# A three-part network on eight cores: order of the layer-norm work, and where the first norm is made

### Which function is being tuned?

```python
# weights of a convolution: sign of (w - mean of w over in-channels and taps)
w0 = w - jnp.mean(w, axis=(1, 2, 3), keepdims=True)
bw = jnp.sign(w0)

def layernorm(x, g, b, eps=1e-05):
    m = x.mean(-1, keepdims=True)
    v = jnp.var(x, axis=-1, keepdims=True)
    return (x - m) * jax.lax.rsqrt(v + eps) * g + b

def forward(x, ...):                     # x: tokens, normed once without gain and bias
    for l in range(2):
        for j in range(2):
            i = l * 2 + j
            h = layernorm(x, ln_a_g[i], ln_a_b[i])
            x = x + nsa(h, Wq[i], Wk[i], Wv[i], Wg[i], Wo[i])   # own, selected and compressed blocks
        h = layernorm(x, ln_f_g[l], ln_f_b[l])
        h = h @ W1[l] + b1[l]
        h = jnp.where(h > 0, h, 0.01 * h)
        x = x + h @ W2[l] + b2[l]
    return x

t = to_tokens(conv_block(x))
t = t + forward(ln(t))
t = t + experts(ln(t))
```

### Which lines change?

- The sum of the convolution weights over taps moves from nine accumulating matmuls to one VectorE reduction per convolution and one matmul. The second image is loaded on SyncE's queue, ahead of the second convolution's weights. ScalarE rounds the identity matrices first.
- Both images' first norms get buffers of their own. The first attention norm of image 0 is made in the convolutions' block, and no longer behind the barrier.
- The norm's bias is no longer added to the token rows by VectorE. It is added on the transposed rows, by the ScalarE copy and the VectorE subtraction that read the bank anyway.
- VectorE does the pieces first in a step. Sums and mean of a norm stand before `unit_max`, the rest right behind it.
- GpSimd does a norm's gain and power one product earlier in `local_scores`, and ahead of the first weighted tile after a feed-forward block.
- TensorE and ScalarE do the second gather of a step ahead of `scores_t` and of `probabilities` and `hot_keys`.

```diff
@@ convolutions, GpSimd
-                for b in range(BATCH):
+                for b in range(BATCH + 1):
+                    if b == BATCH:
+                        pool.wait_ge(st.loads["w_loaded"], 16 * W_DMAS)
+                        pool.wait_ge(centred, 1)
+                        g.tensor_tensor(ln[b].xg[:], ln[b].xc[:], st.ln_gb[:, 0:1, :].to_broadcast([P, TILES, D]), ALU.mult).then_inc(gained, 1)
                     pool.wait_ge(ln_var, b + 1)
-                    inverse_deviation(nc, st, ln).then_inc(pow_ready, 1)
+                    inverse_deviation(nc, st, ln[b]).then_inc(pow_ready, 1)
@@ convolutions, TensorE
-                    pe.wait_ge(w_in[c], 16)
-                    for t in range(TAPS * TAPS):
-                        last = mm(ps_sum[c][:, 0:CH], ones[:], w_raw[0:CH, c, t, :],
-                                  start=t == 0, stop=t == TAPS * TAPS - 1)
-                    last.then_inc(w_summed, 1)
+                    pe.wait_ge(w_reduced, c + 1)
+                    mm(ps_sum[c][:, 0:CH], ones[:], w_part[:, c, :], start=True, stop=True).then_inc(w_summed, 1)
@@ convolutions, VectorE
+                    dve.wait_ge(w_in[c], 16)
+                    v.tensor_reduce(w_part[:, c, :], w_raw[0:CH, c, :, :].rearrange("p t o -> p o t"), X_AXIS, ALU.add).then_inc(w_reduced, 1)
                     dve.wait_ge(w_summed, c + 1)
...
-                    layer_norm(nc, chain, tok[b][:], ln).then_inc(ln_var, 1)
-                    dve.wait_ge(pow_ready, b + 2)
-                    normalised(nc, st.x[b][:], ln).then_inc(x_ready, 1)
-                dve.wait_ge(x_ready, BATCH)
+                    layer_norm(nc, chain, tok[b][:], ln[b]).then_inc(ln_var, 1)
+                dve.wait_ge(pow_ready, 2)
+                normalised(nc, st.x[0][:], ln[0]).then_inc(x_ready, 1)
+                dve.wait_ge(x_ready, 1)
+                layer_norm(nc, chain, st.x[0][:], ln[2], centred=centred).then_inc(ln_var, 1)
+                dve.wait_ge(pow_ready, 3)
+                normalised(nc, st.x[1][:], ln[1]).then_inc(x_ready, 1)
+                dve.wait_ge(gained, 1)
+                dve.wait_ge(pow_ready, 4)
+                normalised_with_gain(nc, st.h[:], ln[2]).then_inc(h_done, 1)
@@ attention, GpSimd, local_scores and weighted_values
-                        if i == CENTRED_AT + 1 and gi % GROUPS == GROUPS - 1:
+                        if i == CENTRED_AT and gi % GROUPS == GROUPS - 1:
...
+                    if has_ffn(gi - 1) and gi + 2 < GIS:
+                        attention_deviation((gi - 1) // GROUPS + BATCH)
                     if units_after:
                         pool.wait_ge(m["local_ready"], (gi + 2) * (BLK + 1))
                     for j in range(0, TILES, 1 if units_after else 2):
                         r = j % BLK
-                        if j == SUMS[FFN_CENTRED_AT][0] + 1 and has_ffn(gi - 1) and gi + 2 < GIS:
-                            attention_deviation((gi - 1) // GROUPS + BATCH)
@@ attention, ScalarE, piece and step
                     elif p.kind in "hF":
                         c0 = int(p.which) * CHUNK
-                        copy(hs[:, c0:c0 + CHUNK], ps[:, :]).then_inc(copied, 1)
+                        nc.scalar.activation(hs[:, c0:c0 + CHUNK], ps[:, :], ACT.Identity, bias=ln_shift(p)).then_inc(copied, 1)
...
+                    if three:
+                        keep_selected(*three, 1)
                     if one:
                         probabilities(*one)
                         hot_keys(*one)
                     if k == 4 and gi:
                         softmax_exps(gi - 1, (gi - 1) % GROUPS)
-                    if three:
-                        keep_selected(*three, 1)
@@ attention, TensorE, step
+                    if three:
+                        gather(*three, 1)
                     if one:
                         scores_t(*one, follows(one))
-                    if three:
-                        gather(*three, 1)
@@ attention, VectorE
                     dve.wait_ge(m["gained"], it)
-                    chain(normalised_with_gain(nc, ln.hn[:], ln))
-                    return tt(h[:], ln.hn[:], gb[:, 1, :].unsqueeze(1).to_broadcast([P, TILES, D]), ALU.add)
+                    return normalised_with_gain(nc, h[:], ln)
...
+                    if p.kind in "hF":
+                        v.scalar_tensor_tensor(out=dst, in0=src, scalar=ln_shift(p)[D:, :], in1=first.bitcast(F32),
+                                               op0=ALU.add, op1=ALU.subtract).then_inc(free, 1)
+                        return
                     tt(dst, src, first.bitcast(F32), ALU.subtract).then_inc(free, 1)
@@ attention, VectorE, step
+                    for p in at_step(gi, k - 1):
+                        piece(p)
                     if k < UNITS:
                         unit_max(gi, gi % GROUPS, k)
+                    for p in at_step(gi, k - 1):
+                        if normed(p):
+                            centre(st.x[image_of(p.gi)][:], [1, 2])
...
                     if three:
                         selected_products(*three, 0)
-                    for p in at_step(gi, k - 1):
-                        piece(p)
                     if three:
                         selected_products(*three, 1)
```

More of the change, by code:

```diff
@@ L120, in __init__ @@
         self.xc = sb(f"ln_centred_{tag}", [P, TILES, D], F32)
-        if tag != "conv":
+        if not tag.startswith("conv"):
             self.xg = sb(f"ln_gained_{tag}", [P, TILES, D], F32)
@@ L140, in conv_phase @@
         ones = sb("conv_ones", [CH, P], F32)
+        w_part = sb("conv_w_row_sums", [CH, 2, CH], F32)
         par = sb("bn_params", [P, 2, 5], F32)
@@ L149, in conv_phase @@
         tok = [sb(f"tokens{b}", [P, TILES, D], F32) for b in range(BATCH)]
-        ln = LnBuffers(sb, "conv")
+        ln = [LnBuffers(sb, f"conv{b}") for b in range(BATCH)] + [LnBuffers(sb, "first")]
         ps_1 = [st.bank[4 * b:4 * b + 2] for b in range(BATCH)]
@@ L162, in conv_phase @@
         cleared = sem("pads_cleared")
+        w_reduced = sem("weight_rows_summed")
         w_summed = sem("weights_summed")
@@ L180, in conv_phase @@
         x_ready = sem("x_ready")
+        centred = sem("first_rows_centred")
+        gained = sem("first_rows_gained")
+        h_done = sem("first_h_ready")
         t_out = sem("tokens_stored")
@@ L190, in valid, with load_image @@
             return ps[:, 0:n * PADW].rearrange("p (y x) -> p y x", x=PADW)[:, :, 0:IMG_W]
+        def load_image(eng, b):
+            for lo, row, first in ((0, 2, 0), (CH, 0, IMG_H // 2 - 2)):
+                eng.dma_start(img[b][lo:lo + CH, row:row + 18, :], io["x"][b][:, first:first + 18, :]).then_inc(img_in[b], 16)
         with nc.Block() as block:
@@ L195, in _, with weights @@
             def _(sp):
-                for c in range(2):
+                def weights(c):
                     sp.dma_start(w_raw[:, c, :, :], io["conv_w"][:, c, :].rearrange("p (t o) -> p t o", o=CH)).then_inc(w_in[c], 16)
-                    if c == 0:
-                        sp.dma_start(par[:], io["conv_params"]).then_inc(par_in, 16)
+                weights(0)
+                sp.dma_start(par[:], io["conv_params"]).then_inc(par_in, 16)
+                load_image(sp, 1)
+                weights(1)
                 load_layer(sp, io, st, 0)
                 load_ffn(sp, io, st, 0)
+                sp.dma_start(st.ln_cols[:], io["ln_cols"]).then_inc(st.loads["cols_loaded"], 16)
                 sp.wait_ge(rows_clear, 1)
@@ L243, in _ @@
                     g.memset(st.rank[:, e:e + 1], float(EXPERTS - e))
-                for b in range(BATCH):
+                for b in range(BATCH + 1):
[3 more added lines that the diff above has]
+                        g.tensor_tensor(ln[b].xg[:], ln[b].xc[:], st.ln_gb[:, 0:1, :].to_broadcast([P, TILES, D]), ALU.mult).then_inc(gained, 1)
                     pool.wait_ge(ln_var, b + 1)
-                    inverse_deviation(nc, st, ln).then_inc(pow_ready, 1)
+                    inverse_deviation(nc, st, ln[b]).then_inc(pow_ready, 1)
             @block.scalar
             def _(act):
-                for b in range(BATCH):
-                    for lo, row, first in ((0, 2, 0), (CH, 0, IMG_H // 2 - 2)):
-                        act.dma_start(img[b][lo:lo + CH, row:row + 18, :], io["x"][b][:, first:first + 18, :]).then_inc(img_in[b], 16)
+                load_image(act, 0)
+                act.wait_ge(made, 2)
+                nc.scalar.activation(st.ident_r[:], st.ident_f[:], ACT.Copy).then_inc(rounded, 1)
+                nc.scalar.activation(st.minus_ident_r[:], st.ident_f[:], ACT.Copy, scale=-1.0).then_inc(rounded, 1)
                 def image_signs(b):
@@ L266, in _ @@
                         image_signs(1)
-                act.wait_ge(made, 2)
-                nc.scalar.activation(st.ident_r[:], st.ident_f[:], ACT.Copy).then_inc(rounded, 1)
```

(56 more changed lines are left out.)

### What does the profiler show before the change?

One profiled execution on the slowest core, in us unless ns is written; L12 is line 12 of the kernel. 1 busy time (PEld: TensorE's weight loads), 2 busy tenths in 40 slices (PEclk: granted clock), 3 DMA queues, 4 the chain that ended last, 5 costly groups with the idle time before them and its releaser, 6 DMA issues. The chain is left out here.

```text
span 1232.5 us, 22681 instructions; the slowest of 8 cores (1212.7 to 1232.5 us)
## 1 busy us (share of the span) xinstructions
PE 1063.7 (86%) x7580; PEld 906.7 (74%) x7580; DVE 868.7 (70%) x1585; ACT 809.0 (66%) x2522; POOL 654.8 (53%) x801
## 2 busy tenths in 40 slices
PE   6389999999999998789977999999999979717998
PEld 5278888888888887679877888888888868614543
DVE  3443877787778678776776677877886785886754
ACT  3357788868877886467854886688777855603553
POOL 2241574857577667453847556665766674541000
PEclk9678999989999999888988999899999998957999
DMA  3032122303220322012210332032203220000000
GB/s 81 23 83 55 31 63 68 71 9 84 46 57 6 91 70 49 1 38 59 68 28 1 87 76 50 3 88 51 52 8 86 68 73 1 10 0 18 4 6 9
DMA packets 39346, 54.52 MB, mean 44 GB/s; under 512 B 11136, under 2 KB 28992, under 8 KB 39104
## 3 DMA queue, kind: packets, MB, share of 16 engines
q1 hardware_dynamic: 38912, 52.48, 18.2%
q10 hardware_dynamic: 320, 0.59, 0.2%
HBM read 5.84 MB, written 1.05 MB: 6 GB/s over the span
## 5 line engine op out<-in xcount | busy, mean ns | idle before, releaser
L1129 PE MATMUL bank<-kv_part,pick 128*128 128x256 f32 x1536 | 248.5, 299 | 0.7 <-ACT pick L901 0.7
L1293 DVE TENSOR_TENSOR k_selected<-bank,tok_queries 128x256 f32<-128x256 f32 x256 | 106.3, 420 | 144.8 <-ACT v_sel L804 144.7
L1129 PEld LDWEIGHTS bank<-kv_part,pick 128*128 128x128 f32 x1536 | 206.9, 195 | 1.1 <-ACT pick L901 1.1
L1108 PEld LDWEIGHTS bank<-v_block_mean,prob_t 128*128 128x128 f32 x1536 | 198.0, 198 | 12.7 <-issue 9.8
L1390 DVE TENSOR_REDUCE o_tok<-v_prod 128x128 f32<-128x512 f32 (+2 forms) x124 | 184.6, 1508 | 25.3 <-POOL v_prod L768 24.7
L1108 PE MATMUL bank<-v_block_mean,prob_t 128*128 128x34 f32 x1536 | 196.5, 274 | 4.7 <-ACT prob_t L893 3.7
L1280 DVE TENSOR_REDUCE c_scores<-bank 128x2 f32<-128x512 f32 (+1 forms) x192 | 132.0, 687 | 77.7 <-PE bank L1059 76.3
L571 POOL TENSOR_TENSOR v_prod<-v_sel,exps 128x512 f32<-128x512 f32 x124 | 134.2, 1082 | 96.8 <-DVE o_tok L1390 70.5
L893 ACT ACTIVATE prob_t<-bank 128x512 f32<-128x512 f32 x192 | 115.1, 599 | 90.6 <-PE bank L1078 90.6
L726 POOL TENSOR_TENSOR v_prod<-tok_queries,tok_keys 128x256 f32<-128x256 f32 (+1 forms) x64 | 110.9, 1743 | 74.1 <-DVE f_scores L1269 72.8
L804 ACT ACTIVATE v_sel<-bank 128x256 f32<-128x256 f32 x256 | 98.5, 385 | 64.4 <-PE bank L1129 63.7
(11 more groups left out here) (273 smaller groups left out, 2297.6 us busy)
## 6 DMA issues: line engine op xcount, KB each, us to landing
q_stack<-q_parts SPq DMA_DIRECT2D x256, 128.0 KB, 2.3
k_stack<-k_part SPq DMA_DIRECT2D x256, 32.0 KB, 1.9
prev_keys<-tok_keys SPq DMA_DIRECT2D x32, 63.5 KB
prev_values<-tok_values_gates SPq DMA_DIRECT2D x32, 63.5 KB
w_in<-attn_w SPq DMA_DIRECT2D x4, 396.0 KB, 3.3
q_parts<-moe_w SPq DMA_DIRECT2D x1, 1024.0 KB, 5.5
image<-x ACTq DMA_DIRECT2D x4, 144.0 KB, 6.8
conv_w_raw<-conv_w SPq DMA_DIRECT2D x2, 288.0 KB, 5.4
```

Source lines behind the costliest of these rows:

```text
L1108: last = mm(PV[:, i * VW:(i + 1) * VW], prob_t[k % 2][:, tile_cols(f * len(tiles) + i)], vc[g][:, f, head, :], start=f == 0, stop=f == nk - 1)
L1129: last = mm(GA[n % 2][:, t * 2 * GD:(t + 1) * 2 * GD], pick[k % 2][:, tile_cols(f * len(tiles) + j - tiles[0])], cols, start=f == 0 and a ...
```

### What were the times without the change?

| | before |
|---|---|
| time, median of 3 runs | 1234.56 us (1233.88 to 1234.6) |
| profiled execution | 1234.3 us, span of its slowest core 1232.5 us |
| spans of the 8 cores | 1212.7 to 1232.5 us |
| PE (TensorE) busy | 1063.7 us (86%) |
| DVE (VectorE) busy | 868.7 us (70%) |
| ACT (ScalarE) busy | 809.0 us (66%) |
| POOL (GpSimd) busy | 654.8 us (53%) |
| granted TensorE clock by core | 0.925 to 0.937 |

### Faster or slower?

Faster: a run takes 3.7% less time than it did.

The changed kernel takes 1188.42 us (median of 4 runs, 1186.65 to 1190.73) against 1234.24 us for the kernel before: a ratio of 0.963, 95% interval 0.9613 to 0.9647, or 45.7 us less. The forecast was 1216 us, with 1204 to 1228 us as its range. The direction was right; the gain was two and a half times the one forecast.

The account below looks back on a forecast made before the run. The prediction took TensorE to set the pace in the attention loop, so that only its starved spells could pay. From 1234.6 us it took 7 us for the head and 12 us for the loop's norms: 1216 us, range 1204 to 1228 us.

Parts of the forecast that it names:

- The head: Before the attention loop: TensorE's first transpose of h comes earlier, 5.5 us from the norms and 1.5 us from the weights, together 7 us.
- the earlier start of the convolutions: Before the loop: the second weight sum shrinks from 4.10 to about 1.2 us, but its weights arrive later; 1.5 us saved.
- the order of the norms: Before the loop: image 1's sums fill a wait and the attention norm follows at once; first transpose at 40.3 us, 5.5 us saved.
- The norms in the loop: In the attention loop: TensorE's five waits for h, 27.4 us in all, shrink by roughly 2.5 us each, 12 us.
- The term of the bias add: In a norm before a feed-forward block: VectorE's bias add, 2.71 us beside GpSimd's product, goes.
- 1 us more: In the loop's norms: starting the chain at the step's front and GpSimd's norm work first may give 1 us more.
- idle time was priced at itself: In the attention loop: the change pays only where TensorE starves; the loop's waits for h were counted as 12 us.
- Pieces first: In the loop's steps: waits for o_t, 7.8 us, shrink by 3 us, c_scores waits may grow as much; counted as zero.
- The feared loss: In the loop's steps: `unit_max` stands behind the pieces, so TensorE's c_scores waits, 18.1 us, may grow by as much as 3 us.
- The rival: In the loop: GpSimd idles for norms, VectorE delays `unit_max`; 24 us lost against 19 gained, 1240 us; slower by over 0.2%: chance 0.05.

### Why was the prediction right in its direction and wrong in its size?

The main cause of the 45.7 us: TensorE starves less in the turns between layers, above all ahead of the feed-forward blocks, and because it starves less, it runs longer at 2.4 GHz. On one core, behind the work ahead of the attention loop (the head), the same 7334 matmul records took 1006.5 us instead of 1027.1 us, and 25.1 us of idle time went: 45.7 us, where the forecast had 12 us of idle time and nothing for the matmuls. Undone one at a time, the loop's four parts (pieces first on VectorE, no bias add there, the norm first on GpSimd, the second gather first on TensorE and ScalarE) cost between 12 and 34 us each, and only together they gain 35 us; the changed head alone gains 10.9 us.

- **The head, forecast as 7 us, was right.** In the trace TensorE's first transpose of h, the normed rows, comes 7.7 us earlier (38.30 instead of 45.98 us): 2.4 us from the earlier start of the convolutions, where 1.5 us were forecast, and the rest from the order of the norms, where 5.5 us were. With the head alone changed the mean span of the cores fell by 7.0 us, and the time of the slowest by 10.9 us, interval 8 to 14 us.
- **The norms in the loop, forecast as five waits times 2.5 us, 12 us, were mis-sized.** The waits for h fell by 16.8 us (27.4 to 10.6 us), and nearly all of that at three of the five: ahead of a feed-forward block a wait fell from 6.63 to 1.32 us, twice the forecast, while the two others together were 7.5 us on one core and are 7.9 us. The term of the bias add was right for the three: 2.7 us. What was too small there was "1 us more" for the earlier start and GpSimd's order: in the first feed-forward turn on one core the way from the output product to h shrank by 5.2 us, 2.7 us the add and 2.5 us the rest.
- **The step that failed most: idle time was priced at itself.** The forecast counted the microseconds in which TensorE waits and nothing for those behind them. The granted clock rose from 0.927 to 0.947 on the median core of a die, 54 us less at 1.2 GHz. The run that shows it as a cause left the kernel before as it was and kept TensorE busy with useless matmuls while it waited for h ahead of the feed-forward blocks: h came no earlier, and the kernel was 10 us faster (ratio 0.9919, interval 0.9891 to 0.9948). For the other waits the same is read from the traces only. On the core whose matmuls took 20.6 us less, the time at 1.2 GHz fell by 57 us. The Trainium skill, "TensorE: Matmul & The Clock Gate", section "HAM oscillation — how this bites in real kernels", prices such time at half its length; by that page 57 us would be an estimated 28 us. The trace shows somewhat less, and TensorE has no work in part of that time (before, from 1085 to 1110 us, it is busy for 0.00 us at a granted clock of 0.50).
- **"Pieces first" was set to zero, a gain for o_t (the feed-forward block's hidden rows) against a loss for c_scores (the result of `unit_max`). This was wrong as a sum of separate terms.** Both waits fell, o_t from 7.8 to 1.9 us and c_scores from 18.1 to 10.2 us. The feared loss was real, but another part of the change took it away: with the order of the second gather alone put back, the waits for c_scores were 22.9 us and the kernel 12 us slower. The forecast gave the gather's order no term at all.
- **The rival, that VectorE and GpSimd hold each other up, was a real mechanism.** It showed in the halves of the change, not in the whole: with the pieces put back but GpSimd's norm kept early, TensorE waited up to 3.2 us for c_scores and the kernel took 0.9904 of the time before; with GpSimd's order put back too, 0.9786. And with the head and the pieces first alone it took 0.9951 of it, no better than with the head alone (0.9912), because GpSimd's gain stood behind a product that waited for VectorE and because `unit_max` came late (waits for c_scores of 24.5 us). A first theory, that the pieces' place by itself is the gain, fell with that run.

Left open: how the 35 us of the loop split between the parts. They interact, so any split depends on the order in which they are undone. The parts of the head were not run apart. What else moves the clock is open too: after the change cores 0 and 1 had nearly the same waits (10.6 and 9.5 us for h), but granted clocks of 0.934 and 0.953 and spans of 1189.0 and 1174.0 us.

### What carries over to other kernels?

An idle spell of the engine that sets the pace is worth more than its length where the clock falls with it: look at the granted clock in the stretch behind the wait, and price both. When a chain of work runs through the queues of several engines, moving it forward on one of them only pays if the next engine's queue lets it through: check what stands ahead of it there, and what that waits for. Before summing the parts of a change, look for parts that share a wait; such parts have to be tried together.

### What did the runs show of the hardware?

A small operation of VectorE can be held up by a long one of GpSimd. After the change, on core 2, a `tensor_scalar` over 8 elements a partition that took 0.17 us before lay beside GpSimd's products:

```profile
476.36 2.13 DVE L1361 TENSOR_SCALAR c_scores<-c_scores 128x8 f32<-128x8 f32 x1
```

```profile
473.83 4.63 POOL L753 TENSOR_TENSOR v_prod<-tok_queries,tok_keys 128x768 f32<-128x768 f32 x2
```

It ended at 478.49 us, just behind the products' end at 478.46 us. On this core, after the change, one copy or `tensor_scalar` in every second period of the loop, eight in all, took 2.1 to 2.4 us (before, the longest was 1.3 us). What this costs the kernel no run isolates. The Trainium skill, "SBUF — State Buffer", section "Who interferes with whom", says that copies and `tensor_scalar` can take ports that GpSimd also uses, and that whoever comes first keeps them for its whole instruction; the trace agrees. That section also says that a VectorE instruction with two SBUF inputs, as a `tensor_tensor` can be, contends with a GpSimd instruction that reads SBUF. The trace agrees: the multiplication that makes h took 1.30 us beside GpSimd's addition and the product behind it, and 0.69 us at the head, where GpSimd was idle.
